# First logits pass: ScalarE normalises a pair ahead of copying logits, and the rows are loaded as 2, 2, 4 and 8 tiles

### What does this kernel compute?

```python
x = x + 0.5 * ffn(layernorm(x), gate_w, shared_wg, shared_wu, shared_wd, exp_wg, exp_wu, exp_wd)
x = x + attention(layernorm(x), ...)
x = x + 0.5 * ffn(layernorm(x), ...)

def ffn(xf, ...):
    scores = sigmoid(xf @ gate_w.T)                  # 2048 x 8 experts
    topk_w, topk_idx = top_k(scores, 2)
    topk_w = 2.5 * topk_w / (topk_w.sum(-1) + 1e-20)
    shared = (silu(xf @ shared_wg.T) * (xf @ shared_wu.T)) @ shared_wd.T
    routed = sum over the 2 picked experts e of topk_w * ((silu(xf @ exp_wg[e].T) * (xf @ exp_wu[e].T)) @ exp_wd[e].T)
    return shared + routed
```

### What was edited?

On ScalarE, the normalisation of tiles 2 and 3 goes ahead of the rounding of the gate weights, and in the loop that of the pair two ahead goes before the copy of the logits. The rows are loaded in four pieces instead of three, the second (tiles 2 and 3) ahead of the gate weights; VectorE waits for the pieces accordingly. In the loop the second layer too runs the new order, though there only its last pair is normalised in it.

```diff
@@ loads (SyncE)
             sp.dma_start(x[:, 0:2, :], x_v[:, 0:2, :]).then_inc(sp_x0, 16)
             load(ident, "ident", sp_id)
             gs = d["gs"].rearrange("(k p) n -> p k n", p=P)
+            sp.dma_start(x[:, 2:4, :], x_v[:, 2:4, :]).then_inc(sp_x1, 16)
             sp.dma_start(gs_raw[:, :, GATE], gs[:, :, GATE]).then_inc(sp_gs, 16)
-            sp.dma_start(x[:, 2:6, :], x_v[:, 2:6, :]).then_inc(sp_x1, 16)
-            sp.dma_start(x[:, 6:NT, :], x_v[:, 6:NT, :]).then_inc(sp_x2, 16)
+            sp.dma_start(x[:, 4:8, :], x_v[:, 4:8, :]).then_inc(sp_x2, 16)
+            sp.dma_start(x[:, 8:NT, :], x_v[:, 8:NT, :]).then_inc(sp_x3, 16)
@@ ScalarE, ffn
                     normalise(1)
                     high_xt(f, 0)
                     high_xt(f, 1)
-                    high_weights("gate")
                     normalise(2)
                     normalise(3)
+                    high_weights("gate")
                 for g in range(NG):
                     if g + 1 < NG:
                         high_xt(f, 2 * g + 2)
                         high_xt(f, 2 * g + 3)
-                    copy_logits(g)
+
                     if 2 * g + 4 < NT and (f == 0 or 2 * g + 4 >= NT - TPS):
                         normalise(2 * g + 4)
                         normalise(2 * g + 5)
+                    copy_logits(g)
                     if f == 0 and g == 4:
                         high_weights("up")
@@ VectorE, ffn
                 def variances_of(i):
                     ts = slice(2 * i, 2 * i + 2)
-                    if f == 0 and i in (1, 3):
-                        dve.wait_ge(sp_x1 if i == 1 else sp_x2, 16)
+                    if f == 0 and i in (1, 2, 4):
+                        dve.wait_ge({1: sp_x1, 2: sp_x2, 4: sp_x3}[i], 16)
```

More of the change, by code:

```diff
@@ L295, in build @@
         sp_x2 = sem("sp_x2")
+        sp_x3 = sem("sp_x3")
         sp_id = sem("sp_id")
```

### What did one profiled run look like?

One profiled execution on the slowest core, in us unless ns is written; L12 is line 12 of the kernel. 1 busy time (PEld: TensorE's weight loads), 2 busy tenths in 40 slices (PEclk: granted clock), 3 DMA queues, 4 the chain that ended last, 5 costly groups with the idle time before them and its releaser, 6 DMA issues.

```text
span 782.8 us, 17217 instructions
## 1 busy us (share of the span) xinstructions
PE 701.3 (90%) x4706; PEld 606.5 (77%) x4706; DVE 556.5 (71%) x1717; ACT 449.1 (57%) x1439; POOL 360.0 (46%) x476
## 2 busy tenths in 40 slices
PE   4899799998859889999999999999997899999991
PEld 2699789897748677787787778778875799899981
DVE  5766877677566857878886786888665954777754
ACT  5534446566446657767676776767775412566630
POOL 3267215455137655345444434534442464355544
PEclk9999999999999999999999999999999999999996
DMA  9424129973402100000000000000002442444446
GB/s 324 197 101 143 59 82 273 281 240 113 162 0 67 56 1 2 1 1 2 0 0 0 0 0 0 0 0 0 1 2 92 180 152 93 115 127 130 122 148 216
DMA packets 40822, 68.14 MB, mean 87 GB/s; under 512 B 9985, under 2 KB 27873, under 8 KB 39457
## 3 DMA queue, kind: packets, MB, share of 16 engines
q1 hardware_dynamic: 33936, 48.15, 19.9%
q0 software_dynamic: 6816, 19.15, 6.4%
HBM read 41.85 MB, written 28.63 MB: 90 GB/s over the span
## 4 chain that ended last, share of the span: by engine, by line
PE 46%; issue 21%; POOL 14%; DVE 12%; DMA 3%; ACT 3%; SPq 0%; POOLq 0%; DVEq 0%; ACTq 0%
PE B L462 12%; PE B L464 9%; PE B L463 9%; POOL prob L1863 8%; POOL qsb L1857 3%; PE B L888 2%; PE B L735 2%; PE B L857 2%; DVE nmax L1665 2%; DVE B L1664 1%; PE B L607 1%; DMA yt_d<-yb,dest 1%; PE B L873 1%; PE B L679 1%; PE B L778 1%
## 5 line engine op out<-in xcount | busy, mean ns | idle before, releaser
L1863 POOL TENSOR_TENSOR prob<-prob,rcp 128x512 f32<-128x512 f32 x96 | 98.8, 1040 | 150.7 <-DVE rcp L1670 150.6
L1171 ACT ACTIVATE prob<-B,nmax 128x128 f32<-128x128 f32 (+1 forms) x256 | 106.1, 432 | 33.7 <-DVE nmax L1665 33.6
L1820 POOL DMA_INDIRECT yt_d<-yb,dest x78 | 77.2, 990 | 86.7 <-ACT yb L1103 73.7
L1801 POOL DMA_INDIRECT xs_d<-xn,slot x64 | 66.5, 1039 | 50.5 <-issue 30.1
L1665 DVE TENSOR_REDUCE nmax<-B 128x2 f32<-128x512 f32 (+1 forms) x96 | 66.4, 691 | 3.3
L1270 DVE TENSOR_TENSOR qtl<-B,qth 128x512 fp32r<-128x512 f32 x32 | 22.1, 689 | 63.4 <-ACT qth L1161 63.4
L462 PE MATMUL B<-we_h,rxh 128*128 x156 | 58.1, 373 | 5.3 <-DVE rxl L1270 2.8
L888 PE MATMUL B<-ident,prob 128*128 128x128 f32 x384 | 57.2, 278 | 0.3 <-ACT pt L1179 0.3
L1171 ACT ACTIVATION_READ_ACCUMULATOR prob<-B,nmax 128x1 f32 x256 | 55.1, 215 | 0.0
L857 PE MATMUL B<-ident,qsb 128*128 128x128 f32 x256 | 40.7, 283 | 15.9 <-POOL qsb L1857 15.9
L1090 ACT ACTIVATE rsilu<-B 128x176 f32<-128x176 f32 x78 | 24.8, 318 | 49.5 <-PE B L464 49.5
(11 more groups left out here) (243 smaller groups left out, 2420.7 us busy)
## 6 DMA issues: line engine op xcount, KB each, us to landing
xs<-xs_d SPq DMA_DIRECT2D x78, 136.0 KB
yg<-yt_d SPq DMA_DIRECT2D x16, 256.0 KB, 4.7
we_raw<-in_we SPq DMA_DIRECT2D x4, 704.0 KB, 9.7
xs_d<-in_padrows SPq DMA_DIRECT2D x16, 136.0 KB, 3.1
keep_d<-web SPq DMA_DIRECT2D x8, 256.0 KB, 3.0
yg_kv<-yt_d SPq DMA_DIRECT2D x8, 256.0 KB, 2.7
web<-keep_d SPq DMA_DIRECT2D x2, 1024.0 KB, 9.8
out<-x SPq DMA_DIRECT2D x16, 128.0 KB, 3.3
```

The lines of the kernel that those rows point to most:

```text
L1171: last = fn(prob[:, u, i * w:(i + 1) * w], B[u][:, i * w:(i + 1) * w], ACT.Exp, bias=nmax[:, u, i:i + 1], accum_out=rsum[:, u, i:i + 1])
L1801: G.indirect_dma_start(out=xs_d[:, :], out_offset=bass.IndirectOffsetOnAxis(slot[:, t, j:j + 1], 0), in_=xn[:, t, :], in_offset=None).then ...
L1820: G.indirect_dma_start(out=yt_d[:, :], out_offset=bass.IndirectOffsetOnAxis(dest[:, s % 4:s % 4 + 1], 0), in_=yb[:, s % NY, :], in_offset= ...
L1863: G.tensor_tensor(place, place, rcp[:, u, 0:nh].unsqueeze(2).broadcast_to([P, nh, 512 // nh]), ALU.mult).then_inc(g_n, 1)
```

### How long did it take before?

| what | us |
| --- | --- |
| median of three runs | 789.31 |
| the profiled execution: its own time | 784.72 |
| its span in the trace | 782.8 |
| TensorE busy in the span | 701.3 (90%) |
| VectorE busy | 556.5 (71%) |
| ScalarE busy | 449.1 (57%) |
| pair transposes of TensorE start at | 6.89, 11.16, 14.58, 17.99, 21.41, 24.82, 28.23, 31.80 |
| idle time of TensorE just ahead of the third to the seventh | 0.95, 0.65, 0.65, 0.65, 0.65 |
| first shared up-projection starts at | 36.64 |

### Did it help?

The edit saved 0.56% of the run time.

| | before | after |
| --- | --- | --- |
| median, us | 787.8 (20 runs, 783.29 to 791.92) | 784.04 (20 runs, 777.72 to 788.42) |
| ratio after to before | | 0.9944, 95% interval 0.9924 to 0.9964 |
| span of the profiled execution, us | 782.8 | 782.4 |
| first shared up-projection starts at, us | 36.64 | 31.91 |
| first transpose of the down-projections, us | 74.58 | 70.48 |

The kernel became faster. The ratio gives 0.56% of 787.8 us, which is 4.4 us; the two medians lie 3.8 us apart. Before the prediction three runs of the kernel before gave 789.31 us; over twenty it is 787.8 us.

A forecast was written before the change was run, and what follows sets the result against it. The prediction took TensorE's waits for ScalarE's normalised rows to bound the logits loop. Its sum was 789.3 less 2.6 for four waits, with 0 for the loads, giving 786.7 us, range 784.9 to 789.1 us.

The forecast's parts named there:

- Four waits of 0.65 us, 2.6 us in all: Logits pass: TensorE's pair transposes wait 0.65 us for ScalarE's normalised rows at four pairs; removing this saves 2.6 us.
- TensorE's own pace of 2.77 us a pair, to the end of the pass: Logits pass: without the waits for ScalarE, the loop goes at TensorE's pace, about 2.77 us a pair instead of 3.42.
- the clock as the way to lose: Strongest way to the other side: two more low-clock stretches of 18 up matmuls cost 4.7 us, giving 791.4 us.
- VectorE's work still fits: Logits pass: VectorE's work for a pair, low parts 0.9 us and variances 1.4 us, still fits the faster pace.
- The loads bring nothing: Pair 1 arrives about 2 us sooner, VectorE's low part slips 0.8 us; pair 2's start unchanged, 0 with 0.4 either way.
- The stage behind it shifts as a whole: After the logits pass: shared up-projections, then downs, start from its end with loads long landed, and shift as a whole.
- The further stretches of low clock that the prediction feared: Two more stretches like 48 to 52 us, clock at 0.76, where an up matmul takes 0.29 instead of 0.16 us.

### Why the prediction missed, and what held

The prediction was 786.7 us, from 789.3 less 2.6, with a range of 784.9 to 789.1 us. Measured were 784.04 us and a ratio of 0.9944, so the direction was right and the size too small: 2.6 us forecast, 4.4 us measured by the ratio and 3.8 us between the medians.

**The main cause of the gain** is that ScalarE's new order (it normalises the pair two ahead before it copies the logits) takes TensorE's waits out of the logits pass. That is worth the waits themselves and, beyond them, TensorE's clock rises from 1.2 to 2.4 GHz in the middle of the pass. With the full change the first shared up-projection starts 4.73 us earlier (31.91 against 36.64 us), and 4.2 us of it are still there 190 us into the program. With the order alone the ratio was 0.9931; with the loads and the early pair 1 alone it was 0.9991 (0.9954 to 1.0028) and the first up-projection started at 36.65 us. With the order of before and matmuls of unused result in four of TensorE's waits, the clock rose too, and the ratio was 0.9925.

**Four waits of 0.65 us, 2.6 us in all: the right waits, priced too low.** They went, but the idle time shown is less than what a wait costs. At the low clock a pair without it took 2.61 us in both traces of the full change, against 3.41 us before, which is 0.80 us; with the order swapped in two rounds only, a wait taken away was worth 0.77 us. Four of them are about 3.2 us. The rest beyond the 0.65 us is in how the matmuls follow each other: in the kernel after, the gate matmuls start 0.74 to 0.77 us behind the transposes instead of 0.83 us, and the transposes 0.31 us behind the turning of the logits, whose shown end is at 0.38 us.

**TensorE's own pace of 2.77 us a pair, to the end of the pass: this is the step that failed.** The pace was 2.61 us at the low clock, as just told, and the low clock did not last: the prediction took the gate matmuls at 0.21 us apart, as the trace of before had them, for the whole pass, and from 19.2 us on they were 0.12 us apart. Of the 4.73 us at the end of the pass, the four waits at 0.80 us are 3.2 us, and the remaining 1.5 us came with the clock. That split is worked out and not measured in the full change, where the clock did not stay low to the end. With the order swapped in two rounds only, the stretch behind the second of them, in which the clock rose and the order was that of before, became 1.9 us shorter (9.91 instead of 11.82 us). The prediction named the clock as the way to lose and said in one sentence that it could also add; no term of the sum stood for it. The Trainium skill, "TensorE: Matmul & The Clock Gate", Part 1, "What's actually happening", says of the clock that "the default state is throttled, and activity releases the throttle". By that rule, taking pauses out of a stretch at the low clock can pay more than the pauses, and the traces of the full change, of the order alone and of the filled waits agree, with gate matmuls going from 0.21 to 0.12 us apart. When the release comes they leave open, as the last section shows.

**VectorE's work still fits: only at the low clock.** The prediction counted VectorE's low parts and variances and left out its routing. VectorE was 69% busy between 20 and 30 us before and 93% after, and TensorE stood 1.32 us for a low part ahead of 24.49 us, because VectorE had the first batch's routing in hand from 22.53 to 23.93 us. Behind that wait the clock fell near 26.2 us, and the end of the pass and the first up-projections ran at 1.2 GHz until about 36.4 us. So VectorE took back a part of what the clock gave.

**The loads bring nothing: held.** Pair 1 came 1.65 us earlier (5.88 against 7.53 us), the low part of the gate weights slipped by 0.7 us, and pair 2 started at 14.56 instead of 14.58 us. In the full change the start may cost a little: TensorE stands idle for 1.81 us ahead of pair 2, where with the order alone it was 0.19 us, and there the clock rose near 15.8 us instead of 19.2 us and the first up-projection started 1.17 us earlier. In the time of the whole kernel the intervals of the two overlap, so this stays open.

**The stage behind it shifts as a whole: nearly.** Of 4.73 us, 4.1 us were left at the start of the down-projections and 4.2 us at the last expert output. The further stretches of low clock that the prediction feared did not come: from the clock's rise in the up-projections to the down-projections the granted clock was 0.95 before (40.0 to 74.58 us) and 0.95 after (36.4 to 70.48 us).

**The level.** The sum started at 789.3 us, the median of three runs; over twenty the kernel before takes 787.8 us. These 1.5 us, which are the scatter of three runs, and the 1.2 us by which the medians differ more than forecast (3.8 against 2.6 us) together carried the result below the range. Neither would have done so alone.

### What carries over to other kernels?

Where matmuls of known width run at half their pace, short regular waits of TensorE can be worth more than their length, as they were here: price them once as waits and once more as a clock that may rise, and put both in the range. Take the price of a wait from the spacing of whole rounds with and without it and not from the idle time alone (0.77 to 0.80 us against 0.65 us here). Then ask at once which engine bounds the loop at the faster clock; here it was VectorE. Whether the clock can bring the gain is cheaply seen by filling the waits with matmuls that nobody reads.

### What did the runs show of the hardware?

- Matmuls of unused result in four of the waits, three of them 0.21 us apart in each, made a kernel of 788 us faster by 0.75% (ratio 0.9925, 0.9890 to 0.9960), while the chain through ScalarE that bounds the pass was untouched in its order.
- The granted clock reads 1.00 in the kernel before from 0 to 48 us, though matmuls of 352 columns start 0.29 us apart until 39.7 us (1.2 GHz) and 0.16 us apart after it. In the kernel after, it reads 1.00 from 16 to 20 us too, though the gate matmuls are 0.21 us apart up to 19.2 us, and 0.50 once the clock has fallen near 26.2 us. So ahead of the first recorded change the column is not to be relied on, and the spacing of equal matmuls has to be read. The Trainium skill, "TensorE: Matmul & The Clock Gate", Part 1, "Seeing it yourself", says that the recorded clock events have been observed to be unreliable and asks for a cross-check; here the spacing served as one.
- What sets the moment of the rise stays open. In all six traces of kernels with waits taken away or filled the clock rose inside the pass, and in the two with all the waits in place it did not. But in the kernel before, TensorE was idle for 0.15 us in all between 28.23 and 39.7 us, and its clock rose only then; with the order swapped in two rounds only it stayed low over 5.4 us without a gap; in the full change it rose after 4.6 us without one. The same kernel rose near 19.2 us in one execution and near 20.2 us in another.
